# A recommender's interaction tower on one core: fourteen tables looked up by product instead of ten, and a new order of work on TensorE

### What is the reference?

```python
e = jnp.stack([tbl_0[ids[:, 0]], ..., tbl_25[ids[:, 25]]], axis=1)      # 512 x 26 x 128
combined = jnp.concatenate([dense[:, None, :], e], axis=1)              # 512 x 27 x 128
interactions = jnp.einsum('bfd,bgd->bfg', combined, combined)
flat = interactions[:, iu0, iu1]                                        # 351 pairs, float32
h = jnp.concatenate([dense, flat, dense], axis=1)                       # 607 columns
h = jnp.maximum(h @ W_top1 + b_top1, 0.0)                               # 512 columns
h = jnp.maximum(h @ W_top2 + b_top2, 0.0)                               # 256 columns
y = h @ W_top3
```

### Which lines change?

Ten tables with 1000 rows are looked up by product for all four tiles. Four tables with 1250 rows (ten blocks of 125 rows) are looked up for tiles 2 and 3 alone. The gathers are 16, 16, 12 and 12 for the tiles, 56 in all, and those of the last tile reuse the buffer of tile 0. One-hot columns have a ring of 16 slots that runs across tables. Dense features and two of the late tables are loaded ahead of the layer weights. The turn copies go through `vecs` in another order of indices. A gram is made in two halves of 64 samples, with other blocks between them for some tiles, and layer 1's pair products are added in two parts, the second part mostly in the middle of the next tile's gram. The order of the blocks on TensorE, ScalarE and VectorE is written out anew.

```diff
--- before.py
+++ after.py
...
+HOT_SLOTS = 16
 FIRST_COMPARES = 3
+LATE_COMPARES = (6, 6, 4, 4)
+TURN_AFTER = (1, 2, 4, 5, 8)
 WARM_UP = 16
-EXTRA_TURNS = 2
-TURNS = ((1, 2, 2), (0, 1, 2))
-ACT_TILES = 1
 class Plan:
-    EARLY = 8
-    LATE = ((2, 0), (2, 1))
-    ROWS = 1000
+    WHOLE = 10
+    LATE = 4
+    LATE_TILE = 2
+    ROWS = (1000, 1250)
     def __init__(self, table_rows, tiles):
-        small = [f for f, rows in enumerate(table_rows) if rows == self.ROWS]
-        self.by_product = small[:self.EARLY + len(self.LATE)]
-        self.first = [0] * self.EARLY + [first for first, _ in self.LATE]
...
-    ahead = [item for tile in turns for item in tile][:NB[0] + EXTRA_TURNS]
+    ahead = turns[0] + turns[1][:1]
     for n in range(NE):
         early.append(("lookup", n))
-        if n >= 1 and ahead:
-            early.append(ahead.pop(0))
-    early += ahead
-    late = [[NE + x for x, (_, phase) in enumerate(plan.LATE) if phase == t] for t in range(NT)]
-    def steps(t):
-        left = [item for item in turns[t + 1] if item not in early] if t + 1 < NT else []
-        made = [("lookup", n) for n in late[t]]
-        a, b, c = TURNS[min(t, 1)]
-        return left[:a], [("pairs", t, 0)] + left[a:b] + [("pairs", t, 1)] + left[b:c], made + left[c:]
-    order = list(early)
-    for t in range(NT):
-        for part in steps(t):
-            order += part
+        for after in TURN_AFTER:
+            if after == n:
+                early.append(ahead.pop(0))
+    order = early + [
+        turns[1][1], turns[1][2], ("lookup", LA), pairs_of[0][0], turns[1][3], pairs_of[0][1], ("lookup", LB),
+        ("lookup", LC), pairs_of[1][0], turns[2][0], turns[2][1], pairs_of[1][1], turns[2][2], ("lookup", LD),
+        pairs_of[2][0], turns[3][0], turns[3][1], pairs_of[2][1], turns[3][2], turns[3][3], pairs_of[3][0], pairs_of[3][1]]
...
+        def wait_for_slot(engine, g):
+            n, count = used(g)
+            if g == hot_at[n + 1] - 1:
+                engine.wait_ge(bank_full, looked_up(n))
+            else:
+                engine.wait_ge(hot_used, count)
...
-            load_weights()
-            for n in range(NE, NP):
-                table(n)
+            table(LA)
+            table(LB)
+            sp.dma_start(wp[:, :, :], w_pairs).then_inc(wp_in, 16)
+            sp.dma_start(w2[:, :, :], W_top2.rearrange("(c p) n -> p c n", p=P)).then_inc(small_in, 16)
+            sp.dma_start(w3[:, :], w3_cols).then_inc(small_in, 16)
+            sp.dma_start(b1[:, :], b1_cols).then_inc(small_in, 16)
+            sp.dma_start(b2[:, :], b2_cols).then_inc(small_in, 16)
+            table(LC)
+            table(LD)
...
+                if t == NT - 1:
+                    pool.wait_ge(bank_full, order.index(turns[0][-1]) + 1)
...
-                    dst = vecs[:, t * P:(t + 1) * P, 1 + s:1 + s + n].rearrange("d b s -> d s b")
-                    src = bank[m][:, 0:n * P].rearrange("d (s b) -> d s b", s=n)
+                    dst = vecs[:, t * P:(t + 1) * P, 1 + s:1 + s + n]
+                    src = bank[m][:, 0:n * P].rearrange("d (s b) -> d b s", s=n)
...
+            split_high(LA)
+            copy_bank(turns[1][1])
+            compare(LA)
+            copy_bank(turns[1][2])
+            split_high(LB)
+            copy_bank(("lookup", LA))
+            compare(LB)
+            copy_bank(pairs_of[0][0])
+            copy_bank(turns[1][3])
+            copy_bank(pairs_of[0][1])
+            split_high(LC)
+            relu1(0)
+            copy_bank(("lookup", LB))
+            compare(LC)
+            split_high(LD)
+            copy_bank(("lookup", LC))
+            relu2(0)
+            copy_bank(pairs_of[1][0])
+            for item in turns[2][:2]:
+                copy_bank(item)
+            copy_bank(pairs_of[1][1])
+            compare(LD)
+            copy_bank(turns[2][2])
+            copy_bank(("lookup", LD))
+            relu1(1)
+            relu2(1)
+            copy_bank(pairs_of[2][0])
+            for item in turns[3][:2]:
+                copy_bank(item)
+            copy_bank(pairs_of[2][1])
+            for item in turns[3][2:]:
+                copy_bank(item)
+            relu1(2)
+            copy_bank(pairs_of[3][0])
+            relu2(2)
+            copy_bank(pairs_of[3][1])
+            relu1(3)
+            relu2(3)
...
+            def first_compares(n):
+                dve.wait_ge(ids_p_in[n], 16)
+                for k in range(ahead_of_low(n)):
+                    compare(n, k)
+            def ahead_of_low(n):
+                return LATE_COMPARES[n - NE] if n >= NE else FIRST_COMPARES if n == 0 else 1
...
+                dve.tensor_copy(y[0:1, t * P:(t + 1) * P], layer3_out()).then_inc(y_ready, 1)
+            for n in range(NE):
                 prepare(n)
+            dve.wait_ge(dense_in, 16)
+            dve.tensor_copy(vecs[:, :, 0], dense[:, :]).then_inc(dense_ready, 1)
+            dve.wait_ge(wd_in, 32)
+            dve.tensor_tensor(wd_ab[:, 0, :], wd_ab[:, 0, :], wd_ab[:, 1, :], ALU.add).then_inc(wd_ready, 1)
+            first_compares(LA)
+            prepare(LA)
+            first_compares(LB)
+            make_grid(0)
+            prepare(LB)
+            first_compares(LC)
+            relu1(0)
+            prepare(LC)
+            make_grid(1)
+            first_compares(LD)
+            prepare(LD)
+            copy_y(0)
+            relu1(1)
+            make_grid(2)
+            copy_y(1)
+            relu1(2)
+            make_grid(3)
+            copy_y(2)
+            relu1(3)
+            copy_y(3)
...
+            gram_next = [0, 0]
+            def begin_gram(t):
+                gram_next[0], gram_next[1] = t, 0
+                pe.wait_ge(bank_copied, vectors(t))
+                if t == 0:
+                    pe.wait_ge(dense_ready, 1)
+                    pe.wait_ge(gram_zeroed, 1)
+                else:
+                    pe.wait_ge(grid_turned, t)
+            def grams(n):
+                t = gram_next[0]
+                for x in range(gram_next[1], min(gram_next[1] + n, P)):
+                    c, i = x // 4, x % 4
+                    b = t * P + QUAD * i + c
+                    col = (c % HALF) * NV
+                    last = pe.matmul(gram[QUAD * i:QUAD * i + NV, c // HALF, col:col + NV],
+                                     vecs[:, b, :], vecs[:, b, :], start=True, stop=True)
+                    if x == P - 1:
+                        last.then_inc(gram_ready, 1)
+                gram_next[1] += n
...
-            for t in range(NT):
-                make_gram(t)
-                if t == 0:
-                    pe.wait_ge(small_in, 64)
-                before_pairs, before_layer1, after = steps(t)
-                if t == 0:
-                    layer1_dense(0, 0)
-                    layer1_dense(0, 1)
-                else:
-                    layer2(t - 1)
-                for item in before_pairs + before_layer1:
-                    fill_bank(item)
-                layer1_pairs(t)
-                for item in after[:-1]:
-                    fill_bank(item)
-                if t + 1 < NT:
-                    layer1_dense(t + 1, 0)
-                    fill_bank(after[-1])
-                    layer1_dense(t + 1, 1)
-            layer2(NT - 1)
-            layer3(NT - 2)
-            layer3(NT - 1)
+            layer1_dense(0)
+            fill_bank(turns[1][1])
+            begin_gram(0)
+            grams(P // 2)
+            fill_bank(turns[1][2])
+            fill_bank(("lookup", LA))
+            grams(P // 2)
+            fill_bank(pairs_of[0][0])
+            fill_bank(turns[1][3])
+            layer1_pairs(0, 0)
+            fill_bank(pairs_of[0][1])
+            begin_gram(1)
+            grams(P // 2)
+            layer1_pairs(0, 1)
+            fill_bank(("lookup", LB))
+            grams(P // 2)
+            layer1_dense(1)
+            fill_bank(("lookup", LC))
+            layer2(0)
+            fill_bank(pairs_of[1][0])
+            for item in turns[2][:2]:
+                fill_bank(item)
+            layer1_pairs(1, 0)
+            fill_bank(pairs_of[1][1])
+            fill_bank(turns[2][2])
+            fill_bank(("lookup", LD))
+            layer3(0)
+            begin_gram(2)
+            grams(P // 2)
+            layer1_pairs(1, 1)
+            grams(P // 2)
+            layer2(1)
+            fill_bank(pairs_of[2][0])
+            fill_bank(turns[3][0])
+            layer1_dense(2)
+            fill_bank(turns[3][1])
+            layer1_pairs(2, 0)
+            fill_bank(pairs_of[2][1])
+            fill_bank(turns[3][2])
+            layer3(1)
+            fill_bank(turns[3][3])
+            begin_gram(3)
+            grams(P // 2)
+            layer1_pairs(2, 1)
+            grams(P // 2)
+            layer2(2)
+            fill_bank(pairs_of[3][0])
+            layer1_dense(3)
+            fill_bank(pairs_of[3][1])
+            layer1_pairs(3, 0)
+            layer3(2)
```

(76 more changed lines are left out.)

175 lines of the change are left out of this document (64 added, 111 removed).

### What did one profiled run look like?

One profiled execution on the slowest core, in us unless ns is written; L12 is line 12 of the kernel. 1 busy time (PEld: TensorE's weight loads), 2 busy tenths in 40 slices (PEclk: granted clock), 3 DMA queues, 4 the chain that ended last, 5 costly groups with the idle time before them and its releaser, 6 DMA issues.

```text
span 113.6 us, 3452 instructions
## 1 busy us (share of the span) xinstructions
PE 93.9 (83%) x1504; PEld 81.1 (71%) x1504; DVE 52.5 (46%) x114; ACT 57.8 (51%) x85; POOL 73.1 (64%) x75
## 2 busy tenths in 40 slices
PE   4969589999999929971698986699969699739993
PEld 4957267888887818651597984699958699639891
DVE  4069398898898895107450580330200432005121
ACT  4044766999999984094017840019280067600431
POOL 3777788777787777777777687776777774000000
PEclk9999976999999995899959999959999999999999
DMA  1899998968889999996122111221122122000000
GB/s 50 192 279 240 239 254 170 267 220 197 234 166 289 300 256 257 253 228 169 53 59 61 48 46 52 68 53 46 46 74 53 46 61 61 0 6 6 0 6 1
DMA packets 6993, 14.50 MB, mean 128 GB/s; under 512 B 2221, under 2 KB 2733, under 8 KB 6978
## 3 DMA queue, kind: packets, MB, share of 16 engines
q1 hardware_dynamic: 4802, 9.81, 33.3%
q0 software_dynamic: 2176, 4.46, 16.1%
HBM read 14.27 MB, written 0.00 MB: 126 GB/s over the span
## 4 chain that ended last, share of the span: by engine, by line
PE 39%; POOL 27%; issue 15%; DMA 9%; ACT 6%; DVE 2%
POOL rows L282 27%; PE gram L530 11%; DMA rows<-tbl,ids_g 7%; ACT vecs L336 6%; PE topC L577 5%; PE turned L514 4%; PE topA L560 4%; PE topB L560 3%; PE turned L499 2%; PE turned L496 2%; PE turned L507 2%; PE topA L555 2%; PE topB L555 2%; DMA ids_g<-gather_ids 1%; PE topC L586 1%
## 5 line engine op out<-in xcount | busy, mean ns | idle before, releaser
L282 POOL DMA_INDIRECT rows<-tbl,ids_g x68 | 72.3, 1063 | 21.6 <-issue 20.4
L336 ACT ACTIVATE vecs<-turned 128x512 f32<-128x512 f32 (+3 forms) x23 | 24.1, 1102 | 16.5 <-PE turned L514 8.9
L396 DVE TENSOR_SCALAR onehot<-ids_p,row_no 125x512 fp32r<-125x512 int32 (+1 forms) x70 | 27.4, 460 | 7.4 <-DMA ids_p<-product_ids 7.4
L530 PE MATMUL gram<-vecs 128*27 128x27 f32 x1024 | 13.7, 193 | 10.1 <-issue 7.5
L496 PE MATMUL turned<-onehot,high 125*128 125x512 f32 (+1 forms) x48 | 19.0, 409 | 1.7 <-ACT high L296 1.7
L530 PEld LDWEIGHTS gram<-vecs 128*27 128x27 f32 x1024 | 11.4, 104 | 12.7 <-issue 9.4
L499 PE MATMUL turned<-onehot,low 125*128 125x512 f32 (+1 forms) x48 | 18.4, 397 | 1.1 <-DVE low L412 1.1
L412 DVE TENSOR_TENSOR low<-raw,high 125x1024 fp32r<-125x1024 f32 (+1 forms) x11 | 12.4, 1132 | 8.4 <-ACT high L296 4.6
L296 ACT ACTIVATE high<-raw 125x1024 fp32r<-125x1024 f32 (+1 forms) x11 | 11.2, 1016 | 8.6 <-DMA raw<-tbl 8.6
L336 ACT ACTIVATE pairs<-turned 117x128 f32<-117x128 f32 (+1 forms) x8 | 2.9, 364 | 23.0 <-PE turned L507 23.0
L514 PE MATMUL turned<-ident,rows 128*128 128x128 f32 x62 | 11.0, 305 | 2.9 <-DMA rows<-tbl,ids_g 2.9
(11 more groups left out here) (53 smaller groups left out, 108.5 us busy)
## 6 DMA issues: line engine op xcount, KB each, us to landing
raw<-tbl SPq DMA_DIRECT2D x9, 448.0 KB
ids_p<-product_ids SPq DMA_DIRECT2D x10, 256.0 KB, 5.1
rows<-tbl,ids_g POOLq DMA_INDIRECT x68, 3.5
wp<-w_pairs SPq DMA_DIRECT2D x1, 702.0 KB
wd_ab<-W_top SPq DMA_DIRECT2D x2, 256.0 KB, 6.9
w<-W_top SPq DMA_DIRECT2D x1, 512.0 KB, 10.8
raw<-tbl SPq DMA_DIRECT2D x9, 52.0 KB
raw<-tbl SPq DMA_DIRECT2D x2, 224.0 KB
```

What stands on the lines that cost most here:

```text
L282: pool.indirect_dma_start(rows[:, at, :], None, tables[plan.gathered[t][s]], bass.IndirectOffsetOnAxis(ap=ids_g[:, at:at + 1], axis=0),).t ...
L336: act.activation(dst, src, ACT.Copy).then_inc(bank_copied, 1)
L396: dve.tensor_scalar(onehot[:, (n % 2) * KT + k, first:B], ids_p[0:KR, n % RING, first:B], row_no[0:KR, k:k + 1], None, ALU.is_equal).then_ ...
L530: last = pe.matmul(gram[QUAD * i:QUAD * i + NV, c // HALF, col:col + NV], vecs[:, b, 0:NV], vecs[:, b, 0:NV], start=True, stop=True)
```

### How fast was the old version?

| | |
|---|---|
| median of 3 runs | 116.2 us (114.52 to 119.46) |
| the profiled execution, its own time | 115.39 us |
| its span in the trace | 113.6 us |
| granted TensorE clock, mean | 0.94 |
| TensorE matmul (PE) busy | 93.9 us (83%) |
| TensorE weight load (PEld) busy | 81.1 us (71%) |
| VectorE (DVE) busy | 52.5 us (46%) |
| ScalarE (ACT) busy | 57.8 us (51%) |
| GpSimd (POOL) busy, the 68 gathers | 73.1 us (64%) |
| HBM read | 14.27 MB |

### Faster or slower?

Run time went up by 6.3%.

The new kernel takes 122.98 us (median of 4 runs, 122.24 to 126.36), the kernel before 115.98 us on the same chips (4 runs, 114.52 to 119.46). The ratio is 1.063, 95% interval 1.048 to 1.077: slower by about 6%.

The account below looks back on a forecast made before the run. TensorE's order was taken to bound the kernel. From a span of 113.6 us, plus 4 early, plus 4.7 later, less 11 removed, came 111.3 us; with 1.8 us between span and time, 113.1, stated as 113.0 us, range 108 to 118.

Parts of the forecast that it names:

- The first gram later by 4 us: Early phase on TensorE: two added full lookups, 8.2 us, less an ended gather wait, half clock and a moved turn.
- 1.6 us coming back: Early phase on TensorE: some 1.6 us of half clock after the 2.04 us wait for gathered rows should end.
- Added work later: TensorE after the first gram: four half-column lookups for two, +5.4 us, less six transposes, 0.7; net +4.7 us.
- Removed, after the start of the first gram: TensorE after the first gram's start: a fuller order fills idle time and restores clock, together 11 us less.
- 6 us of "issue": Grams on TensorE: of 7.5 us "issue" idle, about 6 us goes with halves and large matmuls between them.
- 2.5 us of half clock: After the first gram: clock of 0.84 and 0.82 was worth 2.9 us; fewer pauses give 2.5 back.
- 2.5 us of other waits: After the first gram: last tile's gram waits no more for gathers, layers fill the grid wait; 2.5 us less.
- The strongest way to the other side: Issue gaps follow the unchanged gram matmul count, VectorE delays pairs; only 5 us removed, 119 us; slower by over 2%: 0.15.

### Why was the prediction wrong?

The forecast was 113.0 us, within 108 to 118; measured were 122.98. A lookup here brings table rows into place by TensorE matmuls on a table that has been loaded whole; a gram is 512 small TensorE instructions for a tile of 128 samples. The terms of the forecast's sum, as span, against what was measured:

- The first gram later by 4 us, for two added full lookups. Measured: 2.1 us (49.56 to 51.69). Before the first gram the kernel before had 6.8 us of half clock (15.5 to 18.9 and 42.8 to 46.2) and the new kernel none, where the forecast had counted on 1.6 us coming back.
- Added work later, four lookups of 2.3 us for two of 1.9, less transposes: +4.7 us. Right in kind; at full clock a late lookup took 2.4 us. The first of the four ran at half clock and took 4.4 us.
- Removed, after the start of the first gram: 11 us, of which 6 us of "issue" (idle time of TensorE in the grams that no wait explains) since grams are made in halves, 2.5 us of half clock, 2.5 us of other waits. This is the step that failed, and it failed in the first gram alone. The "issue" is TensorE waiting for its next page of 256 instructions, which comes by DMA. In the second to fourth gram it fell from 4.4 to 0.8 us, as the step said, and with the new order and the old tables it was gone from all four grams. In the first gram, beside full DMA engines, it grew from 3.1 to 7.1 us, so the whole was 7.9 us after 7.5. The clock was at half for 13.7 us from the first gram on (57.5 to 64.4 and 67.8 to 74.6), where the kernel before had 6.8 us there (56.4 to 59.9 and 73.5 to 76.9): more instead of less.
- Put at nothing without a reason: the loads. The sum has TensorE work, gathers and VectorE, but no bytes. The change reads 16.56 MB for 14.27, and at 240 GB/s the 2.3 MB are 9.5 us more of full DMA engines. They were full to about 52 us before, and to about 66 us after: 14 us more, as the gathers beside the loads take a part of the rate.

The measured span is 9.7 us above the forecast one. The "issue" makes 6.4 us of that; the half clock, costed as the forecast did at half of its length, some 5.9 us (3.4 us more in place of 2.5 less); the first gram gives 1.9 us back. The rest is small. The two costs are partly one: the clock was already at half in the last 0.6 us of the first pause.

The main cause of the slowdown is that the bytes of the added loads keep the DMA engines full through the first gram, while TensorE crosses two bounds of its instruction pages in it. Full engines delayed the packets of instructions (they began 5.0 and 6.6 us after the bound before them, 2.4 us in the kernel before) and the gathered rows. The first gram so took 16.6 us for 6.8, of which about 3 are the lookup and the four transposes that moved into it. Shown by experiment: with 2.05 MB of the late tables' loads left out, and all instructions kept, the first pause was 2.3 us for 4.8 and the second was gone, the first gram took 11.7 us, and the kernel took 117.96 us where the kernel before took 118.13, a ratio of 1.033 for the new kernel's 1.063 (0.999 for 1.060 by the medians of all runs). With the page bound also moved ahead of the first gram by 72 small instructions, the gram took 7.3 us and the kernel 115.85 us for 118.13, a ratio of 1.007 (0.981 by the medians): nothing clear is left of the loss, with all the added TensorE work still in place. With the bound moved alone and all bytes loaded, the page pauses went but a 3.6 us wait for gathered rows came up, and the kernel took 120.60 us for 117.58, a ratio of 1.036. Holding the loads back until the gram was done, with the bound moved, made the gram short (6.8 us), and the engines then waited for the held rows: 122.59 us for 117.58.

The strongest way to the other side that was named, slower at 119 us since the issue gaps stay and VectorE is late with the pairs, was right in its direction and near in its number, but by luck: the sum of the gaps stayed (7.9 us after 7.5) because it grew in the first gram and shrank in the others, and not because the number of gram matmuls is the same. VectorE was not what held the tiles: TensorE waited for packed pairs once, 1.7 us in tile 0.

What was right: the pipeline absorbs work. From the second gram on the new kernel took 47.6 us with three late lookups and the second part of tile 0's layer 1 in that stretch, the kernel before 46.5 with one late lookup, so two added lookups of 2.4 us cost 1.1 us. Part of that is the half clock, 1.2 us of it in this stretch for 3.4 us before. With the new tables in the old order the kernel took 133.90 us for 118.25. But the new order with the old tables was no gain either, 121.35 us for 118.25, with 11.9 us of waits for gathered rows for 2.9: the pipeline wants the rows sooner than 68 gathers bring them.

Open: pauses and half clock always went or stayed together to a degree, so how the loss divides between them is not measured. Over the whole span both kernels had 13.7 us of half clock and a mean granted clock of 0.94, at other places. How much of the loss the bytes alone make, about half or all, is not settled either, since the two ratios of the kernels with fewer bytes rest on one run of the kernel before (113.97 us). That adding the same bytes to the kernel before makes it slower was not tried, as no buffer space is left for them.

### What carries over to other kernels?

When work moves from gathers to loads, cost the bytes first: add them up, divide by the rate that the profile shows while the DMA engines are full, and see which later stage the full stretch now reaches. All that comes by DMA there, instructions too, is late. A stretch of many small instructions on TensorE (here 512 in 3.5 us) meets its page bounds as pauses called "issue"; look whether they stand a multiple of 256 instructions apart, and place such stretches where the DMA engines are not full, move the bound into long matmuls, or make the stretch in halves with other work between them. Halves, with the rest of the new order, took the "issue" in the grams from 7.5 us to none where the loads had ended; they did not help beside full engines.

### What did the runs show of the hardware?

A page of TensorE instructions took one packet of 16,384 bytes, 0.9 to 1.5 us of transfer, and TensorE went on 1.3 to 1.6 us after it had landed, in every page pause of over 0.6 us looked at (53.3 to 54.8 us before, 56.6 to 58.2 and 66.1 to 67.7 us after, among others). The pauses do not need full engines: the kernel before had one of 1.95 us in its last gram, from 100.5 to 102.4 us, with a DMA share of 0.02.

A pause of TensorE cost twice: in the last part of one of 4.8 us (53.4 to 58.2 us) the granted clock fell to half, at 57.5 us, and stayed there for 6.8 us, in which ten blocks of a lookup took 4.4 us for 2.4.

GpSimd took 0.94 us for more than half of the gathers, but up to 3.6 us in the early phase, where VectorE was busy without a break (6.00 of 6 us in the window from 26 to 32 us). In the timeline of GpSimd, new order with the old tables:

```profile
26.50 3.60 POOL L298 DMA_INDIRECT rows<-tbl,ids_g  x1 [0.30 <-issue]
30.40 3.61 POOL L298 DMA_INDIRECT rows<-tbl,ids_g  x1 [0.30 <-issue]
...
38.22 0.94 POOL L298 DMA_INDIRECT rows<-tbl,ids_g  x1 [0.30 <-issue]
```

Full DMA engines are not the cause: in the new kernel, from 55.4 to 66 us, their share was 1.02 and each gather took 0.94 or 0.95 us, with VectorE busy for 1.6 of 10.6 us. That VectorE is the cause is argued, not shown, since no run changed it alone.

The turn copy of ScalarE into `vecs` in the order with four adjacent elements written together took 0.69 us for 512 elements a partition (at 52.57 us in the kernel after), where the old order took 1.19 us (at 59.10 us before). It was off the path that decided here.
